# Softmax sums of the upper right scores taken by ACT in the query layout, and twelve whole bursts of the product with V

**Profile.** One profiled execution on the slowest core, in us unless ns is written; L12 is line 12 of the kernel. 1 busy time (PEld: TensorE's weight loads), 2 busy tenths in 40 slices (PEclk: granted clock), 3 DMA queues, 4 the chain that ended last, 5 costly groups with the idle time before them and its releaser, 6 DMA issues. The chain is left out here.

```text
span 1825.5 us, 34760 instructions
## 1 busy us (share of the span) xinstructions
PE 1589.8 (87%) x10326; PEld 771.7 (42%) x10327; DVE 1017.4 (56%) x1782; ACT 811.5 (44%) x1457; POOL 540.6 (30%) x666
## 2 busy tenths in 40 slices
PE   5989999999999999999999443599999999999900
PEld 3531333333332333233332233366766776676600
DVE  5779777776776777677771676211212111121178
ACT  2322777776776777677778201122222222222200
POOL 5333434344343344333342366200000000000076
PEclk9986999999999999999999655799999999999955
DMA  3583102222211222201200742211011011101044
GB/s 122 175 180 106 27 14 33 36 36 37 36 23 15 36 36 36 37 18 19 36 1 2 272 159 84 78 35 34 29 34 34 32 32 34 34 29 34 26 137 142
DMA packets 80682, 105.99 MB, mean 58 GB/s; under 512 B 9392, under 2 KB 62128, under 8 KB 80560
## 3 DMA queue, kind: packets, MB, share of 16 engines
q1 hardware_dynamic: 74416, 87.59, 19.7%
q0 software_dynamic: 6144, 16.79, 3.0%
HBM read 68.82 MB, written 35.52 MB: 57 GB/s over the span
## 5 line engine op out<-in xcount | busy, mean ns | idle before, releaser
L1081 DVE TENSOR_REDUCE negmax<-ps 128x1 f32<-128x1024 f32 x512 | 623.7, 1223 | 180.6 <-PE ps L839 174.4
L720 ACT ACTIVATE wfc<-ps 128x512 f32<-128x512 f32 x1024 | 607.0, 597 | 226.6 <-PE ps L861 190.3
L861 PE MATMUL ps<-arena 120*128 120x512 bf16 x704 | 271.3, 390 | 0.9
L957 PE MATMUL ps<-wfc,yx 128*128 x568 | 257.3, 596 | 0.8 <-DVE yx L1263 0.6
L977 PE MATMUL ps<-arena,yx 128*128 x1136 | 257.0, 379 | 0.4 <-ACT yx L765 0.4
L839 PE MATMUL ps<-arena 96*128 96x512 bf16 x704 | 229.5, 410 | 18.5 <-issue 9.5
L660 POOL DMA_INDIRECT yx<-expert_out,pos x64 | 61.6, 963 | 597.7 <-DMA expert_out<-yx 578.5
L977 PEld LDWEIGHTS ps<-arena,yx 128*128 128x128 f32 x1136 | 210.4, 190 | 26.8 <-issue 1.1
L619 POOL TENSOR_TENSOR wfc<-wfc,causal 128x512 f32<-128x512 f32 x128 | 162.8, 1272 | 197.5 <-ACT wfc L720 184.3
L889 PE MATMUL ps<-wfc 128*17 128x256 f32 (+3 forms) x2816 | 188.1, 348 | 0.7 <-POOL wfc L619 0.7
L762 ACT ACTIVATE yx<-ps 128x512 f32<-128x512 f32 x142 | 84.8, 598 | 220.6 <-PE ps L957 220.6
(11 more groups left out here) (154 smaller groups left out, 1344.8 us busy)
## 6 DMA issues: line engine op xcount, KB each, us to landing
arena<-qk_parts SPq DMA_DIRECT2D x132, 128.0 KB, 5.4
qk_parts<-x SPq DMA_DIRECT2D x32, 384.0 KB, 2.6
yx<-expert_in SPq DMA_DIRECT2D x71, 128.0 KB, 2.0
expert_out<-yx SPq DMA_DIRECT2D x71, 128.0 KB, 1.7
wfc<-in_L_ffn_w_fc SPq DMA_DIRECT2D x16, 512.0 KB, 9.8
arena<-in_L_ffn_w_proj SPq DMA_DIRECT2D x8, 1024.0 KB, 12.9
wfc<-qk_parts SPq DMA_DIRECT2D x60, 128.0 KB, 5.7
yx<-in_L_attn_content SPq DMA_DIRECT2D x8, 512.0 KB, 3.9
```

Of the source, the lines that this page charges most:

```text
L720: nc.scalar.activation(et_sb[b % NET][:, hl, :], bk(ebank(c)), ACT.Exp).then_inc(s_expB, 1)
L861: nc.tensor.matmul(bk(ebank(c)), ks[v][0:MROW + MR, hl, i * P:(i + 1) * P], qs[v][0:MROW + MR, hl, hf * 512:(hf + 1) * 512], start=True, s ...
L957: ins = nc.tensor.matmul(bk(1 + hf), xsT[:, kc, :], wfc[:, ds(off + (kc * FF + hf * 512), 512)], start=(kc == 0), stop=(kc == KC - 1))
L1081: nc.vector.tensor_reduce(negmax[:, hl % 2, i:i + 1], ps[:, 2 * (k % 2):2 * (k % 2) + 2, :], AX.XY, ALU.max, negate=True).then_inc(s_max, 1)
```

**Starting point.**

| what | value |
|---|---|
| time, median of 3 runs | 1828.39 us (1825.56 to 1828.72) |
| profiled execution: its time, its span | 1827.47 us, 1825.5 us |
| busy PE, DVE, ACT, POOL over the span | 87%, 56%, 44%, 30% |
| busy PE, DVE, ACT in 450 to 550 us | 100.00, 78.13, 74.72 us of 100 |
| granted clock in 450 to 550 us | 1.00 |
| reductions of the scores (L1081), whole run | 512 of 1223 ns, 623.7 us |
| exponentials of the chunks (L720), whole run | 1024 of 597 ns, 607.0 us |

**Computes.**

```python
scores = jnp.einsum('bqhd,bkhd->bhqk', Q, K) / math.sqrt(HEAD_DIM)
alpha = jax.nn.softmax(scores, axis=-1)
causal = jnp.tril(jnp.ones((n, n), dtype=bool))
alpha = jnp.where(causal, alpha, jnp.zeros((), dtype=alpha.dtype))
Y = jnp.einsum('bhqk,bkhd->bqhd', alpha, V).reshape(b, n, d)
```

**Change tried.** For the key tiles 4 to 7 and the queries of tiles 0 to 3, all above the diagonal, the chunks and their bursts go. In place of them ACT takes the exponential of the second score bank of a tile of the queries 0 to 3, once DVE has its maximum, with that maximum as the bias, and adds it up along the row (`accum_out`); the result is written back to the same bank and not used. The order of the query tiles alternates so that the tiles 0 to 3 come in even units, in bank 1. DVE adds these sums to the denominator of the first half. The 12 bursts that are left are issued whole, with three in eight units, and ahead of the scores of their unit.

```diff
-        S_ORDER = (0, 7, 6, 1, 2, 5, 4, 3)
-        BURSTS = tuple((i, hf) for hf in range(2) for i in range(QT))
+        HQ = QT // 2
+        S_ORDER = (0, 7, 1, 6, 2, 5, 3, 4)
+        BURSTS = tuple((i, 0) for i in range(HQ)) + tuple((i, 1) for i in range(QT))
-        LAG_M, LAG_E, LAG_B, LAG_P = 9, 10, 7, 2
-        NPC = 2
+        LAG_M, LAG_E, LAG_B = 9, 10, 6
+        NPC = 1
-        at_chunk = [U + LAG_B + U * c // NCH for c in range(NCH)]
+        CHUNKS_IN_8 = (0, 0, 1, 2, 3, 3, 4, 4, 5, 5, 6, 7)
+        BURST_IN_8 = (4, 6, 9)
+        at_chunk = [U + LAG_B + 8 * (c // 12) + CHUNKS_IN_8[c % 12] for c in range(NCH)]
-        at_piece = [at_mask[n // NPC] + LAG_P + n % NPC for n in range(NPC * NBU)]
+        at_piece = [U + LAG_B + 8 * (b // 3) + BURST_IN_8[b % 3] for b in range(NBU)]
...
# ACT, after the chunks of the unit
+                    if live(p, 0) and k % 2 == 1:
+                        hl, i = k // QT, S_ORDER[(k - 1) % QT]
+                        act.wait_ge(s_max, U * p + k)
+                        if k == 1:
+                            wait_pos(act, s_dt, p - 2)
+                        nc.scalar.activation(bk(1), bk(1), ACT.Exp, bias=negmax[:, hl % 2, i:i + 1],
+                                             accum_out=den_u[:, u, hl, i:i + 1]).then_inc(s_up, 1)
...
# TensorE: order of a unit before: turn, scores, m, chunk, pieces, chunk
+                    pieces(p, u, k)
+                    todo = due(at_chunk, k)
+                    chunk(p, u, *todo[0])
+                    if live(p, 0):
...
+                        for hf in range(2):
+                            if hf == 1 and k % 2 == 0:
+                                wait_pos(pe, s_up, U // 2 * p + k // 2)
+                            ins = nc.tensor.matmul(bk(2 * (k % 2) + hf), ...)
...
+                    for c, back in todo[1:]:
+                        chunk(p, u, c, back)
...
# DVE, normalizing the first half of the queries
+                        if b == 0:
+                            dve.wait_ge(s_up, U // 2 * (g + 1))
+                            nc.vector.tensor_tensor(den_t[:, :, :], o4[:, :, :, DH],
+                                                    den_u[:, v].rearrange("p h i -> p i h"), ALU.add).then_inc(s_dt, 1)
+                            dve.wait_ge(s_dt, g + 1)
+                        nc.vector.reciprocal(rden[:, sl, :], den_t[:, :, :] if b == 0 else o4[:, :, :, DH])
```

More of the change, by code:

```diff
@@ L104, in sandwich @@
         rden = sb("rden", [P, QT, 4])
+        den_u = sb("den_u", [P, NSL, GH, QT // 2])
+        den_t = sb("den_t", [P, QT // 2, 4])
         mparts = sb("mparts", [P, 2, 3, QT], BF16)
@@ L206, in sandwich @@
         s_max = sem("s_max")
+        s_up = sem("s_up")
+        s_dt = sem("s_dt")
         s_sp = sem("s_sp")
@@ L303, in sandwich @@
         NDG = sum(diagonal(b) for b in range(NBU))
-        at_chunk = [U + LAG_B + U * c // NCH for c in range(NCH)]
+        CHUNKS_IN_8 = (0, 0, 1, 2, 3, 3, 4, 4, 5, 5, 6, 7)
+        BURST_IN_8 = (4, 6, 9)
+        at_chunk = [U + LAG_B + 8 * (c // 12) + CHUNKS_IN_8[c % 12] for c in range(NCH)]
         at_mask = [at_chunk[GH * b + GH - 1] for b in range(NBU)]
-        at_piece = [at_mask[n // NPC] + LAG_P + n % NPC for n in range(NPC * NBU)]
+        at_piece = [U + LAG_B + 8 * (b // 3) + BURST_IN_8[b % 3] for b in range(NBU)]
+        assert all(at_piece[b] >= at_mask[b] + 2 for b in range(NBU))
         ends = [max(b for b in range(NBU) if BURSTS[b][1] == hf) for hf in range(2)]
@@ L314, in segments @@
             up = upper(b)
[L315 to L323, removed]
+            out = [("n", 0, up)] if up else []
+            if up < 512:
+                out.append(("v", up, 512))
+            if diagonal(b):
+                out.append(("d", up - P, up))
+            return out
         at_m = [QT * hl + LAG_M for hl in range(GH)]
@@ L358, in free_bank @@
                 return
-        PV0 = [at_piece[NPC * (b + 1 - QT)] for b in ends]
-        for hl, x in enumerate(at_m):
[L362 to L366, removed]
+        begins = [min(b for b in range(NBU) if BURSTS[b][1] == hf) for hf in range(2)]
+        pv0 = [at_piece[NPC * b] for b in begins]
+        M_BANK = (6, 7, 6, 6)
+        M_BEFORE_PV = (GH + 1, GH + 2)
+        M_AFTER_NORM = (2, 2, 1, 2)
+        for hl, x in enumerate(at_m):
+            hf = M_BANK[hl] - 6
+            assert 0 < (x - at_norm[hf]) % U < (pv0[hf] - at_norm[hf]) % U
+            assert M_AFTER_NORM[hl] == (at_norm[hf] + (x - at_norm[hf]) % U) // U
         CRT, CRP = 5, 3
@@ L720, in body @@
                         nc.scalar.activation(et_sb[b % NET][:, hl, :], bk(ebank(c)), ACT.Exp).then_inc(s_expB, 1)
+                    if live(p, 0) and k % 2 == 1:
+                        hl, i = k // QT, S_ORDER[(k - 1) % QT]
+                        assert i < HQ
+                        act.wait_ge(s_max, U * p + k)
[3 more added lines that the diff above has]
+                                             accum_out=den_u[:, u, hl, i:i + 1]).then_inc(s_up, 1)
             groups(act, body)
@@ L820, in _ @@
             pe.wait_ge(s_ve, 2 * NB * CPB)
[L822 to L864, removed]
@@ new lines, in chunk @@
+            def chunk(p, u, c, back):
+                if not live(p, back):
+                    return
+                g, (b, hl) = p - back, divmod(c, GH)
+                v, (i, hf) = (u - back) % NSL, BURSTS[b]
+                if b == 0:
+                    pe.wait_ge(s_ex, GH * g + hl + 1)
+                free_bank(pe, p, c)
+                nc.tensor.matmul(bk(ebank(c)),
+                                 ks[v][0:MROW + MR, hl, i * P:(i + 1) * P],
+                                 qs[v][0:MROW + MR, hl, hf * 512:(hf + 1) * 512],
+                                 start=True, stop=True).then_inc(s_ST, 1)
@@ L892, in pieces, with body @@
                         ins.then_inc(s_pv, 1)
+            def body(p, u):
+                for k in range(U):
+                    for b, back in due(at_turn, k):
+                        if not live(p, back):
+                            continue
+                        pe.wait_ge(s_poc, 2 * (p - back) + b + 1)
+                        for t in range(4):
+                            ins = nc.tensor.transpose(bk(6 + b)[:, t * P:(t + 1) * P],
+                                                      po_sb[:, (4 * b + t) * P:(4 * b + t + 1) * P], ident[:, :])
+                        ins.then_inc(s_T4, 1)
+                    pieces(p, u, k)
+                    todo = due(at_chunk, k)
+                    chunk(p, u, *todo[0])
+                    if live(p, 0):
+                        hl, i = k // QT, S_ORDER[k % QT]
+                        if k == 0:
+                            pe.wait_ge(s_ld[u], 16 * 2 * TERMS * ((p - u) // NSL + 1) if isinstance(p, int) else
+                                       (16 * 2 * TERMS // NSL) * (p + (NSL - u)))
+                        wait_pos(pe, s_max, U * p + k - 1)
+                        for hf in range(2):
+                            if hf == 1 and k % 2 == 0:
+                                wait_pos(pe, s_up, U // 2 * p + k // 2)
+                            ins = nc.tensor.matmul(bk(2 * (k % 2) + hf), qs[u][0:SROWS, hl, i * P:(i + 1) * P],
+                                                   ks[u][0:SROWS, hl, hf * 512:(hf + 1) * 512], start=True, stop=True)
+                        ins.then_inc(s_S, 1)
+                    for hl, back in due(at_m, k):
+                        if not live(p, back):
+                            continue
+                        h = GH * (p - back) + hl
+                        pe.wait_ge(s_sp, 4 * h + 4)
+                        past = p - M_AFTER_NORM[hl]
+                        wait_pos(pe, s_norm, 2 * past + M_BANK[hl] - 5 if not isinstance(p, int) or past >= 0 else 0)
+                        nc.tensor.matmul(bk(M_BANK[hl])[MROW:MROW + MR, 0:P],
+                                         mparts[:, hl % 2].rearrange("p s i -> p (s i)"), identb[:, :],
+                                         start=True, stop=True).then_inc(s_mtp, 1)
+                    for c, back in todo[1:]:
+                        chunk(p, u, c, back)
             pe.wait_ge(s_poz, 1)
@@ L1093, in body @@
                             continue
-                        g = p - back
+                        g, v = p - back, (u - back) % NSL
                         o4 = bk(6 + b).rearrange("p (i h r) -> p i h r", i=4, h=GH)
@@ L1097, in body @@
                         dve.wait_ge(s_T4, 2 * g + b + 1)
-                        nc.vector.reciprocal(rden[:, sl, :], o4[:, :, :, DH]).then_inc(s_rc, 1)
+                        if b == 0:
+                            dve.wait_ge(s_up, U // 2 * (g + 1))
+                            nc.vector.tensor_tensor(den_t[:, :, :], o4[:, :, :, DH],
+                                                    den_u[:, v].rearrange("p h i -> p i h"), ALU.add).then_inc(s_dt, 1)
```

(3 more changed lines are left out.)

**Effect.** New time over old: 1.0068, so slower.

The changed kernel took 1839.31 us (median of 9 runs, 1836.58 to 1843.26) against 1827.15 us for the kernel before in the same comparison: a ratio of 1.0068, 95% interval 1.0057 to 1.0079. It is slower by 12 us. A gain of 82 us was forecast.

A forecast was written before the change was run, and what follows sets the result against it. TensorE bound the loop at 1.70 us a unit; afterwards four close limits (TensorE, ACT, DVE, a new ring) would overlap imperfectly at 1.53. Saving 512 x 0.17 = 87 us, it predicted 1745 us, range 1698 to 1798.

The forecast's parts named there:

- the ring: Attention loop: reduction 1.22, ACT's pass 0.6, score 0.4, waits some 0.3, in series; at least 2.5 us for two units.
- the ring's floor: Shortest way round DVE, ACT and TensorE in the attention loop: at least 2.5 us for two units.
- one limit among four: Attention loop: TensorE 1.41 us a unit, ACT 1.2 plus accumulating, DVE about 1.35, ring at least 2.5 for two units.
- The counter-case of the prediction: Pass waits behind up to two chunk passes: 3.7 us a pair, loop 950 us, kernel about 1905; slower 0.06.
- 0.1 us saved at each of three switches: TensorE in eight units: whole bursts save perhaps 0.1 us at each of 3 switches, from second chunk 0.31 against first 0.23.
- The averages by engine: Attention loop, us a unit after the change: TensorE 1.41 (11.3 for eight), ACT 1.2 plus accumulating, DVE about 1.35.
- 1.53 was forecast: Attention loop: expected us a unit after the change, 0.17 less than 1.70, as four close limits don't overlap perfectly.
- its own sum: Whole kernel: the saving of 512 x 0.17 = 87 us taken from the kernel before; the stated forecast was 1745 us.
- the loop as 870 us: Attention loop before the change: 512 units at 1.70 us, from 235 reductions between 350 and 750 us.
- its 0.17 us a unit: Attention loop: expected saving on each of 512 units, from 1.70 to 1.53 us, 87 us in all.

**Why the prediction was wrong.**

The forecast was 1745 us, a gain of 82 us. The change took 12 us more instead.

**The main cause is a ring that the change puts between DVE, ACT and TensorE.** The pass of ACT that sums the upper right scores reads a score bank after DVE has its maximum, and TensorE may fill that bank again only when the pass is over. With a pass of about the same length left on ACT, with the same wait for DVE, but on a tile that TensorE needn't wait for (and the denominators so without the upper part), the kernel took 1786.75 us in place of 1839.31, 52.6 us less, and 41 us less than the kernel before. With each burst issued in two halves in two units, in both kernels, the same edit was worth 62.3 us (1830.15 to 1767.83). The first group of the loop, which has no chunk and no burst yet, shows the ring by itself: its 32 units took 38.2 us before, 44.7 us in the changed kernel, and 38.2 us again with the pass off the ring, at a granted clock of 0.50 to 0.51 in all three.

**The step that failed is the size of this ring: the prediction took the ring's floor for its length and left out ACT's queue.** It saw the ring and set it at no less than 2.5 us for two units: reduction 1.22, pass 0.6, score 0.4, waits 0.3, and so took it for one limit among four, below the 3.06 us that it forecast for a pair. Worked out from the starts and ends in the trace, groups 3 to 14 of 0 to 15, the mean parts of the way round in the changed kernel are (the second score is the one into the bank that the pass holds)

```
reduction of an even unit                     1.22 us
its end to the start of ACT's pass            0.63
pass and reading of the sum                   0.78
to the weight load of the second score        0.16
from there to the next even unit's reduction  0.61
sum, two units                                3.40
```

and 3.40 us is what a pair of units took, 1.70 a unit, where it was 3.38 before the change. The five parts follow each other from one even unit to the next, so they add up to the pair whatever limits it; that the ring does is shown by the runs above, and in 79 of 100 pairs the weight load of the second score came within 0.15 us of the end of the reading. Taken at their shortest, the same five parts make 2.51 us: the floor of 2.5 was right. The pass in it was too short, since accumulating adds a second instruction (662 and 203 ns, 0.78 us from start to end), and the waits too long by as much. What the floor lacks is the queue. The pass stood 0.63 us on the mean after its input was ready, and for 0.51 us of that ACT worked on the exponentials of chunks. The counter-case of the prediction, a pass behind two others and 3.7 us for a pair, was the right mechanism with about one chunk too many; slower was given a chance of 0.06. How much the queue alone costs is open, as no run put the pass ahead of the chunks.

TensorE works through its matmuls in order, so all that stands behind the held score is held too: the chunk that followed it started at 514.92, 0.22 us behind the score at 514.70, though its inputs were there. The Trainium skill, on its page "TensorE: Matmul & The Clock Gate", in "Step-by-step: what each phase is for", says that TensorE pulls weight loads ahead but that "The MATMULs themselves stay in program order"; the trace agrees, by those two starts.

**Whole bursts were taken for a small gain and are a cost.** The prediction put them down as 0.1 us saved at each of three switches. Whole bursts alone, in the kernel before, cost 19.7 us (1827.38 to 1847.09). With the ring gone, half bursts in place of whole ones brought 18.9 us (1786.75 to 1767.83; the transposition of one head's maxima went two units later with it, and a like move without halves gave nothing). In the changed kernel a whole burst, 1.2 us in the median, stands ahead of the scores in three units of eight. In those steps a unit took 1.96 to 2.59 us, and the others can't fall below DVE's 1.14 to make up for it, since TensorE may be only two units ahead. The averages by engine, on which the sum was built, don't show that. As the unit lengths read, a unit costs its slowest engine, and short and long units don't cancel. With the ring in place the halves brought only 9.2 us, so each cost hides part of the other: the ring is worth 53 to 62 us and the bursts 9 to 19, by which is taken away first. That the bursts now stand ahead of the scores, and that the order of the query tiles changed, was in every run of the changed kernel and was not tested by itself.

**The rest of the forecast is in part open.** The two costs together are 71.5 us, and with neither (and without the upper part in the denominators) the kernel took 1767.83 us, 59 us below the kernel before. That leaves 23 us to the 1745 forecast. A unit of groups 3 to 14 then took 1.58 us, where 1.53 was forecast and 1.69 was measured before. The forecast itself is 4 us above its own sum, 1828 - 87 = 1741. It took the loop as 870 us from the units in mid-loop, where 839 pass from the first reduction to the last, and it counted its 0.17 us a unit on all 512 units, while the first group has no work that the change takes away and took 38 us with and without it. Which wait makes up the remaining 0.05 us a unit is not shown. Waits of TensorE for POOL (the parts of the maxima, then the causal mask) are a candidate: taking away the first for three heads of four gave 6.6 us with the ring in place and nothing without it, while the wait for the mask grew from 12.2 to 22.5 us in a stretch of 400 us. To take both away was not tried.

So the work did leave TensorE (busy 390 to 338 us of 400), but the time turned into standing: in 400 us its weight loads waited 67 us for the new pass, 53 us for the chunk banks, 42 for POOL and 29 for DVE, against some 34 in all before. Such sums say who holds TensorE and not what it costs: when the kernel before got whole bursts and nothing else, the wait for the chunk banks rose from 18 to 143 us in the same stretch, and the kernel lost 20.

**What to carry to other kernels.**

Before work is moved to an engine with time to spare, draw the loop of buffers through it: the time from a bank's filling to its next one, with the queue of the engine that gets the work and with each instruction of the operation, not only its busy time. An operation that holds a scarce bank belongs off that loop, which is what the runs show; a bank of its own, or a place ahead of the other work of its engine, are ways to get there that were not tried here. In a lockstep with two buffers count each kind of unit by its slowest engine and add those up; splitting a long piece so that no unit is long was worth 19 us here (9 with the ring in place), and joining pieces to save switches cost 20.

**What the runs showed of the hardware.**

- A pass of ACT with an accumulated sum appears as two instructions, 662 ns and 203 ns for 128x512 in PSUM, which overlap a little: 0.78 us from the start of the first to the end of the second, and the second score that waits for the pass starts behind the latter (reading ended at 514.64, matmul at 514.70); the plain exponential of that size from PSUM into SBUF takes 596 ns. From SBUF to SBUF the accumulating pass took 718 and 192 ns.
- Reductions of 1.22 us that follow each other without a wait start 1.13 to 1.14 us apart.
- A stall of up to 2.1 us of TensorE on DVE once in a group went with a granted clock of 0.94 in the stretch from 350 to 750 us, where it was 0.99 without it: the clock fell to 1.2 GHz about once in a group, for 3.4 to 6.8 us. With the stall gone the kernel was faster by 41.8 us, or 2.6 us a group, which is more than the stall itself. What part of it is the clock's was not taken apart.
